# Weighted sums of the gated rows in PSUM, and their last product in float32

### What does this kernel compute?

```python
def _qlora_linear(x, wq, A, B):
    w = jnp.tile(wq, (1, 4))
    base = x @ w.T
    lora = x @ A.T @ B.T
    return base + lora * LORA_SCALING        # LORA_SCALING = 1/2
gate = jax.nn.silu(_qlora_linear(x, w1q, a1, b1))
up = _qlora_linear(x, w3q, a3, b3)
return _qlora_linear(gate * up, w2q, a2, b2) # h = 1376, rank r = 2
```

### What was edited?

The two running sums are kept in PSUM banks 5 and 6 (`l_bank`); the part that GpSimd adds stays in SBUF (`lsec`). The sums are no longer split: ScalarE copies the first one to SBUF, VectorE writes the second one there together with GpSimd's part, and `lora_out` makes two float32 products in place of four float32r ones. The down products of a half go through two banks in place of three. Tile 11 makes its second sum on VectorE. `sel` is read from the constants, without a copy. The diff, cut to its core:

```diff
-        sel_raw = cst[:, 4 * P:4 * P + 2 * STK]
+        sel = cst[:, 4 * P:4 * P + 2 * STK].rearrange("p (r c) -> p r c", r=RANK)
...
-        lacc0 = sb(r3, "lacc0", [P, RANK + 1, HALF])
+        lsec = sb(r3, "lsec", [P, 2, HALF])
...
-        lo_h = sb(r3, "lo_h", [P, RANK, HALF], F32R)
-        lo_l = sb(r3, "lo_l", [P, RANK, HALF], F32R)
+        lora = sb(r3, "lora", [P, RANK, HALF])
...
-        down_bank = [4, 5, 7, 4, 5, 7, 4, 0]
+        down_bank = [4, 7, 4, 7, 4, 7, 0, 2]
+        l_bank, v_bank = [5, 6], [7, 3]
...
+        def alone(i):
+            return i % 2 == 0 or i % UPS == UPS - 1
...
         def weighed(i):
-            return 3 * (i // 2) + 2 + i % 2
+            return sum(2 if alone(j) else 1 for j in range(i + 1))
...
             def lora_out(hf):
-                pe.wait_ge(seld, 1)
-                pe.wait_ge(l_lod, hf + 1)
+                pe.wait_ge(l_first, hf + 1)
+                pe.wait_ge(l_second, hf + 1)
                 if hf == 1:
-                    pe.wait_ge(v3_lo, 1)
+                    pe.wait_ge(gated, 2 * UPS)
                 for r in range(RANK):
-                    pe.matmul(ps[0:STK, 6, :], sel[:, r, :], lo_h[:, r, :], start=(r == 0), stop=False)
-                    mm = pe.matmul(ps[0:STK, 6, :], sel[:, r, :], lo_l[:, r, :], start=False,
+                    mm = pe.matmul(ps[0:STK, v_bank[hf], :], sel[:, r, :], lora[:, r, :], start=(r == 0),
                                    stop=(r == RANK - 1))
...
-                    if 3 <= b < B - 1:
-                        pe.wait_ge(outd, b - 2)
-                    if b == B - 1:
+                    if 2 <= b < 6:
+                        pe.wait_ge(outd, b - 1)
+                    if b >= 6:
                         pe.wait_ge(gated, 2 * UPS - 1)
...
-            def split_lora(hf):
-                act.wait_ge(l_sum, hf + 1)
+            def take_lora(hf):
+                act.wait_ge(l_dve, weighed((hf + 1) * UPS - 1) - 1)
                 if hf == 1:
                     act.wait_ge(vm, 1)
-                act.copy(lo_h[:], lacc[hf][:, 0:RANK, :]).then_inc(l_hid, 1)
+                act.copy(lora[:, 0, :], ps[:, l_bank[0], :]).then_inc(l_first, 1)
...
-                for r in range(RANK):
-                    if r == 1 and i % 2 and i < 2 * UPS - 1:
-                        continue
+                for r in range(RANK if alone(i) else 1):
                     c = a2c[0:rows, t * 4 + j, r:r + 1]
+                    acc = ps[0:rows, l_bank[r], :]
...
-                        dve.scalar_tensor_tensor(out=lacc[hf][0:rows, r, :], in0=gated_tile(i), scalar=c,
-                                                 in1=lacc[hf][0:rows, r, :], op0=ALU.mult, op1=ALU.add)\
-                           .then_inc(l_dve, 1)
+                        dve.wait_ge(l_dve, weighed(i - 1) - (1 if r == 0 and alone(i - 1) else 0))
+                        dve.scalar_tensor_tensor(out=acc, in0=gated_tile(i), scalar=c, in1=acc,
+                                                 op0=ALU.mult, op1=ALU.add).then_inc(l_dve, 1)
...
             def sum_lora(hf):
-                dve.wait_ge(l_dve, (hf + 1) * UPS * 3 // 2 + hf)
-                dve.wait_ge(l_pool, (hf + 1) * (UPS // 2 - 1) - hf)
-                dve.tensor_tensor(lacc[hf][:, 1, :], lacc[hf][:, 1, :], lacc[hf][:, RANK, :], ALU.add)\
-                   .then_inc(l_sum, 1)
-
-            def split_lora(hf):
-                dve.wait_ge(l_hid, hf + 1)
-                dve.tensor_tensor(lo_l[:], lacc[hf][:, 0:RANK, :], f(lo_h[:]), ALU.subtract)\
-                   .then_inc(l_lod, 1)
+                dve.wait_ge(l_dve, weighed((hf + 1) * UPS - 1))
+                dve.wait_ge(l_pool, added((hf + 1) * UPS - 1))
+                if hf == 1:
+                    dve.wait_ge(vm, 1)
+                dve.tensor_tensor(lora[:, 1, :], ps[:, l_bank[1], :], lsec[:, hf, :], ALU.add)\
+                   .then_inc(l_second, 1)
...
                 if i:
                     weigh(i - 1)
+                if i == UPS:
+                    sum_lora(0)
...
-                if i == UPS + 1:
-                    sum_lora(0)
-                if i == UPS + 2:
-                    split_lora(0)
```

More of the change, by code:

```diff
@@ L205, in decoder_block @@
         gs_l = sb(r3, "gs_l", [P, FT, HALF], F32R)
-        sel = sb(r3, "sel", [P, RANK, STK], F32R)
-        gap_3 = sb(r3, "gap_3", [P, 2 * 256 - RANK * STK])
+        gap_3 = sb(r3, "gap_3", [P, 2 * 256])
         gsum = sb(r3, "gsum", [P, FT, HALF])
-        lacc0 = sb(r3, "lacc0", [P, RANK + 1, HALF])
+        lsec = sb(r3, "lsec", [P, 2, HALF])
         sil = sb(r3, "sil", [P, 2, HALF])
@@ L215, in decoder_block @@
         g2_l = sb(r3, "g2_l", [P, FT, D], F32R)
-        lo_h = sb(r3, "lo_h", [P, RANK, HALF], F32R)
-        lo_l = sb(r3, "lo_l", [P, RANK, HALF], F32R)
+        lora = sb(r3, "lora", [P, RANK, HALF])
         ost = sb(r3, "ost", [P, 4, D])
-        lacc1 = sb(r3, "lacc1", [P, RANK + 1, HALF])
-        lacc = [lacc0, lacc1]
         r3.close()
@@ L247, in decoder_block @@
         g2_hi, g2_lo = sem("g2_hi"), sem("g2_lo")
-        bd_hi, bd_lo, seld = sem("bd_hi"), sem("bd_lo"), sem("seld")
+        bd_hi, bd_lo = sem("bd_hi"), sem("bd_lo")
         t3, t3_hi, t3_lo, xsum = sem("t3"), sem("t3_hi"), sem("t3_lo"), sem("xsum")
@@ L253, in decoder_block @@
                                                 sem("gs_hid"), sem("gs_lod"))
-        l_dve, prodd, l_pool, l_sum = sem("l_dve"), sem("prodd"), sem("l_pool"), sem("l_sum")
-        l_hid, l_lod, vm, v3_hi, v3_lo = (sem("l_hid"), sem("l_lod"), sem("vm"), sem("v3_hi"),
-                                          sem("v3_lo"))
+        l_dve, prodd, l_pool = sem("l_dve"), sem("prodd"), sem("l_pool")
+        l_first, l_second, vm, v3_hi, v3_lo = (sem("l_first"), sem("l_second"), sem("vm"), sem("v3_hi"),
+                                               sem("v3_lo"))
         down, outd, stored = sem("down"), sem("outd"), [sem(f"stored{i}") for i in range(4)]
@@ L338, in up_of, with aside, added @@
             return i // UPS, t, i % 4, min(P, FQ - t * P)
+        def alone(i):
+            return i % 2 == 0 or i % UPS == UPS - 1
         def weighed(i):
-            return 3 * (i // 2) + 2 + i % 2
+            return sum(2 if alone(j) else 1 for j in range(i + 1))
+        def aside(i):
+            return sum(not alone(j) for j in range(i + 1))
+        def added(i):
+            return sum(not alone(j) and j % UPS != 1 for j in range(i + 1))
         loop_slots = range(FIRST, FIRST + BODY)
@@ L797, in weigh @@
                 if i % UPS == 1:
-                    dst = lacc[hf][0:rows, RANK, :]
+                    dst = lsec[0:rows, hf, :]
                 else:
-                    if i >= 5:
-                        act.wait_ge(l_pool, i // 2 - 1 - hf)
+                    if added(i - 1):
+                        act.wait_ge(l_pool, added(i - 1))
                     dst = prod[0:rows, :]
@@ L824, in split_v @@
                     act.wait_ge(down, 4)
-                act.mul(v_s[:], ps[0:STK, 6, :], LORA_SCALE).then_inc(v3_hi, 1)
+                act.mul(v_s[:], ps[0:STK, v_bank[hf], :], LORA_SCALE).then_inc(v3_hi, 1)
             load_table(ACT.Exp)
@@ L840, in _ @@
                 silu(i)
-                if i % 2 and i < 2 * UPS - 1:
+                if not alone(i):
                     weigh(i)
+                if i == UPS:
+                    take_lora(0)
                 if i == 1:
@@ L850, in _ @@
                     split_sum(1)
-                    act.copy(sel[:], sel_raw.rearrange("p (r c) -> p r c", r=RANK)).then_inc(seld, 1)
-                if i == UPS + 2:
-                    split_lora(0)
                 if i == UPS + 4:
@@ L860, in _ @@
             split_gs(1, FT - 1)
-            split_lora(1)
+            take_lora(1)
             split_v(1)
@@ L1091, in gate_up @@
                     if j % 2:
-                        dve.wait_ge(prodd, i // 2)
+                        dve.wait_ge(prodd, aside(i - 2))
                 dve.tensor_tensor(gated_tile(i), ps[0:rows, 2 + i % 2, :], sil[0:rows, i % 2, :], ALU.mult)\
@@ L1099, in weigh @@
                 dve.wait_ge(gated, i + 1)
-                for r in range(RANK):
-                    if r == 1 and i % 2 and i < 2 * UPS - 1:
-                        continue
+                for r in range(RANK if alone(i) else 1):
                     c = a2c[0:rows, t * 4 + j, r:r + 1]
+                    acc = ps[0:rows, l_bank[r], :]
                     if i % UPS == 0:
-                        dve.tensor_scalar(lacc[hf][:, r, :], gated_tile(i), c, None, ALU.mult)\
-                           .then_inc(l_dve, 1)
-                    else:
-                        dve.wait_ge(l_dve, weighed(i - 2 if r and i % 2 == 0 else i - 1)
-                                    - (r == 0 and i % 2))
-                        dve.scalar_tensor_tensor(out=lacc[hf][0:rows, r, :], in0=gated_tile(i), scalar=c,
```

(30 more changed lines are left out.)

### Where does the old version spend its time?

How to read it: one execution, slowest core, us unless ns; L and a number is a source line. 1 busy time by engine, 2 the same in 40 slices (tenths; PEclk the granted TensorE clock), 3 DMA queues, 4 the chain that set the end, 5 groups by cost and what they waited for, 6 DMA issues and landing times. The chain is left out here.

```text
span 737.7 us, 11793 instructions
## 1 busy us (share of the span) xinstructions
PE 704.4 (95%) x3624; PEld 584.0 (79%) x3624; DVE 515.2 (70%) x1304; ACT 302.6 (41%) x903; POOL 359.0 (49%) x299
## 2 busy tenths in 40 slices
PE   6799999999999999999999999999999999978895
PEld 5567888888888888888888888888888878755664
DVE  5867666666765766666656666676666668999976
ACT  4552344253434334335343434334333347634331
POOL 1688534354744433545524444455343424566552
PEclk9999999999999999999999999999999999999998
DMA  8532101111111000102110010121110042000011
GB/s 301 167 86 87 44 30 29 30 43 29 52 51 43 28 29 15 57 28 57 43 30 28 28 43 28 29 71 43 30 29 1 1 136 60 1 0 1 0 58 57
DMA packets 19630, 35.50 MB, mean 48 GB/s; under 512 B 2635, under 2 KB 3659, under 8 KB 19587
## 3 DMA queue, kind: packets, MB, share of 16 engines
q1 hardware_dynamic: 19587, 35.01, 15.8%
HBM read 32.91 MB, written 2.10 MB: 47 GB/s over the span
## 5 line engine op out<-in xcount | busy, mean ns | idle before, releaser
L1240 POOL TENSOR_TENSOR pr<-pr,rc 128x512 f32<-128x512 f32 x64 | 66.6, 1041 | 294.3 <-DVE rc L1054 294.3
L725 ACT CAST pT_h<-ps 128x512 fp32r<-128x512 f32 x64 | 37.6, 587 | 242.2 <-PE ps L511 242.2
L995 DVE TENSOR_TENSOR pT_l<-ps,pT_h 128x512 fp32r<-128x512 f32 x64 | 44.2, 691 | 101.6 <-ACT pT_h L725 101.6
L261 PE MATMUL ps<-wo_h,o_h 128*128 128x512 f32 x256 | 105.9, 414 | 2.6 <-DVE o_l L1018 2.3
L1211 POOL TENSOR_TENSOR qr<-qr,rot 128x512 f32<-128x512 f32 x80 | 102.5, 1288 | 9.9 <-DVE rot L944 9.8
L763 ACT ACTIVATE pr<-pr,nmx 128x128 f32<-128x128 f32 x256 | 99.7, 393 | 12.7 <-DVE nmx L1035 12.7
L261 PE MATMUL ps<-xT_h,wq_h 128*128 128x512 f32 x256 | 104.1, 407 | 0.8 <-DVE rot L944 0.7
L263 PE MATMUL ps<-wo_h,o_l 128*128 128x512 f32 x256 | 100.8, 394 | 0.0
L263 PE MATMUL ps<-xT_h,wq_l 128*128 128x512 f32 x256 | 100.2, 391 | 0.0
L262 PE MATMUL ps<-wo_l,o_h 128*128 128x512 f32 x256 | 100.2, 391 | 0.0
L262 PE MATMUL ps<-xT_l,wq_h 128*128 128x512 f32 x256 | 99.7, 389 | 0.0
(11 more groups left out here) (160 smaller groups left out, 1543.9 us busy)
## 6 DMA issues: line engine op xcount, KB each, us to landing
stg<-in_stream SPq DMA_DIRECT2D x96, 256.0 KB, 2.6
xres<-in_x SPq DMA_DIRECT2D x8, 256.0 KB, 7.0
out<-ost SPq DMA_DIRECT2D x8, 256.0 KB, 2.1
spm<-in_spmask SPq DMA_DIRECT2D x1, 1024.0 KB, 8.7
g_raw<-in_w1q SPq DMA_DIRECT2D x1, 688.0 KB, 4.1
g_raw<-in_w3q SPq DMA_DIRECT2D x1, 688.0 KB, 7.6
bg_raw<-in_bg_rows SPq DMA_DIRECT2D x1, 516.0 KB, 8.9
bu_raw<-in_bu_rows SPq DMA_DIRECT2D x1, 516.0 KB, 11.0
```

The source lines that it names most:

```text
L261: pe.matmul(dst, a_hi, b_hi, start=first, stop=False)
L995: dve.tensor_tensor(pT_l[:], ps[:, 4, :], f(pT_h[:]), ALU.subtract).then_inc(pT_lod, 1)
L1240: pool.tensor_tensor(pr[:, n % 2], pr[:, n % 2], rc[:, n % 2, :].rearrange("p (h a) -> p h a", a=1) .to_broadcast([P, HG, P]), ALU.mult).t ...
```

### How fast was the old version?

| quantity | value |
| --- | --- |
| median of the timed runs | 739.22 us |
| the profiled execution's own time | 739.78 us |
| its span | 737.7 us |
| TensorE matmul busy | 704.4 us (95%) |
| VectorE busy | 515.2 us (70%) |
| GpSimd busy | 359.0 us (49%) |
| ScalarE busy | 302.6 us (41%) |
| float32 products of the attention scores, 128x128 (line 500) | 512 records, 67.4 us busy in all, two records for each product |

### What happened to the run time?

Faster: a run takes 1.3% less time than it did.

The changed kernel takes 729.29 us (median; 728.42 to 731.16) against 739.22 us before: a ratio of 0.9867, 95% interval 0.9843 to 0.9891, so faster by 9.9 us. The profiled execution took 731.16 us, with a span of 729.0 us.

What follows compares the result with a forecast made beforehand. VectorE was taken to set the pace in the feed-forward part, TensorE during the down products. 7 + 2.5 - 1 + about 1 of shorter waits gave some 9.5 us saved: 729.7 us, range 725.5 to 734.5.

Steps and rivals of the forecast that it cites:

- VectorE bounds the gated tiles before the down products, and 7 us of its saving reach the end there: Feed-forward part, before the first half's down products: VectorE sets the pace, and 7 us of its saved work shortens the kernel.
- the 8 us that TensorE was reckoned to have to spare: Before the first half's down products: TensorE, waiting at each tile for the gated product, has about 8 us to spare.
- A sum in PSUM costs 0.69 us: Weighted additions of full tiles: with the sum in PSUM each takes about 0.69 us instead of 1117 ns.
- the 14 forecast: Feed-forward part: VectorE loses about 14 us of work, not all of which reaches the end.
- The split that goes away counts 3.5 us of those 14: VectorE's two low parts of the sums, 1.77 us each, go away, saving 3.5 us of its work.
- Nothing is won during the down products, and two banks do not bind: First half's down products: TensorE sets the pace, so no gain; an output addition is much shorter than ten products (2.3 us).
- about 1 us of shorter waits: Last term of the forecast's sum, not tied to a place: shorter waits gain about 1 us.
- At the end TensorE's wait shrinks by 2.5 us: Ahead of the last row tile: four additions shrink from 5.04 to 2.8 us, TensorE's idle 2.90 us by about 2.5.
- The float32 products cost 1 us at the end and another, partly hidden, in the middle: Last product: two float32 products take 2.1 us against 0.9 to 1.7 for four float32r, losing 1 us at each place.

### Why was the prediction right, and which of its terms were off?

The main cause, shown by four kernels: a weighted addition that reads both its large operands from SBUF and a GpSimd addition in SBUF slow each other down, and moving the running sums to PSUM ends that. With only the sums put back into SBUF the kernel takes 739.37 us, the time of before; with the sums in SBUF and GpSimd cut to 8 of 512 columns it takes 728.26 us; with the same cut and the sums in PSUM 728.59 us; the changed kernel itself takes 729.29 us. Neither SBUF nor GpSimd's load costs the time alone, but both together, some 10 us.

- *VectorE bounds the gated tiles before the down products, and 7 us of its saving reach the end there.* Held: from the first to the 18th gated tile the time fell from 49.30 to 42.02 us, 7.3 us. VectorE was busy for 47.16 us of it and is now for 39.02, 8.1 us less. The 7 us were chosen below the 8 us that TensorE was reckoned to have to spare, and not worked out for this stretch; that they came out so close is in part luck. The Trainium skill, page "SBUF — State Buffer", section "Who interferes with whom", has this as a rule: a VectorE instruction with two SBUF inputs contends with a GpSimd instruction that reads SBUF, one with at most one SBUF input (outside the two-port modes) does not. This case's rows agree: 733 to 1786 ns with two SBUF inputs, 741 to 751 ns with one. The same page of the Trainium skill, section "SBUF: two separate sides", also says that the one that starts first keeps the shared pair of ports for its whole instruction, and the other waits. The rows fit that: both engines lengthened (VectorE's median from 746 to 1006 ns, GpSimd's from 1290 to 1664 ns), as either can come second, and the longest weighted addition, 1786 ns, stays below the sum of the two undisturbed (742 and 1290 ns). The prediction counted the slowdown on VectorE only; GpSimd's part of it was not foreseen.
- *A sum in PSUM costs 0.69 us.* It costs 0.746 us; over 26 additions that is 1.5 us less saving. Not foreseen at all: the first term of a sum, a multiplication by a column, took 582 ns on average in SBUF (475 at least) and takes 742 ns with its result in PSUM; there are four of them, so that is 0.6 us more. The Trainium skill, page "VectorE: DVE Perf Modes", section "What auto-detection actually checks", says that a float32 operation gets its double rate only with a single source and with source and result in SBUF; the quicker 475 ns with both in SBUF agree with that in direction, though 742 is not twice 475. VectorE's work in the feed-forward part fell from 74.12 to 60.85 us, 13.3 us against the 14 forecast.
- *The split that goes away counts 3.5 us of those 14.* This term was wrong as a gain: with the finished sums split into high and low parts again, and multiplied in four float32r products, the kernel takes 728.68 us, no more than without it. VectorE had that much idle time once the additions were short (from the first to the 18th gated tile 39.02 busy of 42.02 us; 40.03 of 41.51 with the split). The step that failed was to put the split into one pool of saved work with the additions and to take half of that pool as time; the additions carried the gain.
- *Nothing is won during the down products, and two banks do not bind.* Held nearly: from the 18th to the 24th tile 21.13 became 20.64 us, and TensorE is busy all through. These 0.5 us, and 0.7 us by which the last part shrank (below), stand in place of *about 1 us of shorter waits*, a term that the prediction drew from no row.
- *At the end TensorE's wait shrinks by 2.5 us.* Held in size: 2.90 to 0.54 us. The wait has changed hands: the last to arrive is now GpSimd's sum of the last row tile. With GpSimd's additions cut to 8 of 512 columns the last stretch, from the 24th tile on, is 15.33 us in place of 15.80, so this new wait is worth half a microsecond.
- *The float32 products cost 1 us at the end and another, partly hidden, in the middle.* Too much. Two products of 512 columns are four records in 1.72 us, not 2.1. In the middle four float32r products had taken about 0.9 us, but up to the 18th tile the changed kernel and the one with the split put back take the same time within 0.5 us (42.02 and 41.51). At the end nothing was lost, because before TensorE, after its idle 2.9 us, was granted half its clock there (1.2 of 2.4 GHz), and its four float32r products took 1.7 us too. With the split put back into the changed kernel they ran at full clock and took 1.0 us, but TensorE first stood idle for 0.49 us until the low part of the sums was there. The last part, from the last row tile's first product on, even shrank from 11.32 to 10.64 us, at a mean granted clock of 0.98 in place of 0.83.

The errors partly cancelled: a split that was worth nothing and dearer PSUM operations on one side, a clock that held at the end and cheaper float32 products on the other. That the forecast of 729.7 us lay within half a microsecond of the measured 729.29 us is therefore partly luck: the main cause was right, but the worth of the split and the cost of the float32 products were not, and the shorter waits were drawn from no row.

### What carries over to other kernels?

Where VectorE bounds a stage and GpSimd adds in SBUF beside it, compare the minimum and the median of VectorE's operations with two SBUF operands. Here a gap (733 against 1006 ns) was time that GpSimd took away, and sums in free PSUM banks got it back on both engines. Try the same operations with GpSimd cut to a few columns: here that told in one run that a sum in SBUF was not slow by itself (728.26 us), and putting the sums alone back into SBUF (739.37 us) told that the split and the order were not the gain. Work taken off an engine is not a gain where that engine has idle time: the split was worth nothing.

### What did the runs show of the hardware that was not expected?

The slowdown is mutual: with the sums out of SBUF the median of GpSimd's additions of gated tiles fell from 1664 to 1290 ns, though its own instruction was unchanged. It shows best where GpSimd adds only 8 of 512 columns. Its addition then has a median of 638 ns beside sums in SBUF and of 200 ns beside sums in PSUM, while VectorE's additions stay between 734 and 750 ns in both. First with the sums in SBUF, then in PSUM:

```profile
L1297 POOL TENSOR_TENSOR gsum<-gsum,gate x18: 200/638/644, 653.2 to 711.2; 128x8 f32<-128x8 f32 x12, 88x8 f32<-88x8 f32 x6
...
L1296 POOL TENSOR_TENSOR gsum<-gsum,gate x18: 196/200/573, 653.4 to 711.8; 128x8 f32<-128x8 f32 x12, 88x8 f32<-88x8 f32 x6
```

A wait for VectorE was also followed by a fall of TensorE's clock. Before, TensorE idled from about 672.7 us to 674.78 us behind a VectorE subtraction of 1.78 us, and from 676 to 678 us it was granted half its clock (1.2 of 2.4 GHz); the kernel after has a mean granted clock of 1.00 from its first gated tile to its 18th. Before, in steps of 2 us (busy time and count of PE, PEld, DVE, ACT and POOL, then PEclk, DMA share and GB/s):

```profile
672.00:674.00 2.00, 0.70 (x4) 0.16 (x2) 1.97 (x2) 0.59 (x1) 0.73 (x1) 1.00 0.00 0
674.00:676.00 2.00, 1.22 (x5) 0.84 (x6) 1.88 (x4) 0.00 (x0) 0.00 (x0) 0.98 0.00 0
676.00:678.00 2.00, 2.00 (x6) 1.28 (x5) 2.00 (x4) 1.14 (x2) 0.44 (x1) 0.50 0.00 0
678.00:680.00 2.00, 2.00 (x7) 1.25 (x7) 1.65 (x3) 0.17 (x1) 2.00 (x2) 0.67 0.00 0
```

At half clock float32r products of 512 columns follow each other at 0.43 us (starts at 676.06, 676.49 and 676.91 us), at full clock at 0.23. How much of the 7.3 us that were won from the first to the 18th gated tile came by way of the clock was not measured apart, but the clock does not go with the time there: with the split put back the mean clock was 0.96 and the stretch 41.51 us, against 1.00 and 42.02; with the sums back in SBUF it was 0.89 and 48.30 us, against 0.97 and 49.30 in the kernel before.
